# Rotary pairs: partner rows swapped by SBUF transfers in place of a second product, in two attention stages

### Which function is being tuned?

```python
# layer 0: 16 heads, rope dimension 32, head dimension 8, latent rank 32
kv_c = x @ W_kv
kv_c = kv_c * rsqrt(mean(kv_c * kv_c, -1) + 1e-6) * g_kv   # the key norm factor, one for each token
q_c = x @ W_q
k_content, v, q_content = heads(kv_c @ W_kdec, 8), heads(kv_c @ W_vdec, 8), heads(q_c @ W_qdec, 8)
k_rope, q_rope = heads(x @ W_krope, 32), heads(q_c @ W_qrope, 32)
rope = lambda y: y * cos + concatenate([-y[..., d2:], y[..., :d2]], -1) * sin
q = concatenate([q_content, rope(q_rope)], -1)
k = concatenate([k_content, rope(k_rope)], -1)
attn = softmax(where(causal, q @ k.T / sqrt(40), -inf))

# layer 1: 16 heads of 8, rope over all 8, with a relative bias of each head
q, k, v = heads(x @ Wq), heads(x @ Wk), heads(x @ Wv)
q, k = rope(q), rope(k)
```

### Which lines change?

The rotary dimensions of each head lie in pairs (0, d/2, 1, d/2+1, ...), in the weights and the tables. A rotary step makes one product; VectorE multiplies it with both tables (it reads the product twice), two transfers from SBUF to SBUF move every odd row to its even neighbour and back, and GpSimd adds the result. In the first attention four such products can be under way, the addition comes two steps later in GpSimd's order, and the steps are in a new order; the key norm factors are transposed and written to DRAM once in the opening and read back for each sequence, broadcast over the partitions. In the second attention the key comes ahead of the query, and the query is added one step later than before.

```diff
 def opening_stage(...):
-            pe.matmul(bank[6][:, :], fold["wqT"], fold["wqrot"], start=True, stop=True).then_inc(folded, 1)
...
+            sp.wait_ge(rkv_out, 1 + CREDIT)
+            sp.dma_start(rms_rows, rkv_rows[:, :]).then_inc(rms_stored, 16)
...
+            pe.wait_ge(rkv_ready, 1 + CREDIT)
+            pe.transpose(bank[3][0:TILES + 4, 0:P], rkv[:, :], ident).then_inc(rkv_turned, 1)
...
+class PairedNarrow(NarrowSteps):
+    def alloc_pairs(self, sb, sem, B, S):
+        B["tt"] = [sb(f"tt{i}", [P, 2, SEQ]) for i in range(self.turns)]
+        B["tr"] = [sb(f"tr{i}", [P, SEQ]) for i in range(self.turns)]
...
+    def multiply_tables(self, dve, core, B, PRE, j, table):
+        return dve.tensor_tensor(B["tt"][self.rank(j) % self.turns][:, :, :], over(PRE[:, 0:SEQ], [P, 2, SEQ], 1),
+                                 table.rearrange("p (a t) -> p a t", a=2), ALU.mult)
+
+    def swap(self, sp, B, S, seq, j):
+        k = self.rank(j) % self.turns
+        sp.wait_ge(S[self.out_of(j)], self.nth_out(seq, j) + CREDIT)
+        for odd in range(2):
+            sp.dma_start(every_other(B["tr"][k][:, :], odd), every_other(B["tt"][k][:, 1, :], 1 - odd)
+                         ).then_inc(S[f"swapped{k}"], 16)
+
+    def add_swapped(self, pool, B, S, seq, j, dst):
+        r = self.rank(j)
+        k = r % self.turns
+        pool.wait_ge(S[f"swapped{k}"], 32 * (seq * (self.ropes // self.turns) + r // self.turns + 1) + CREDIT)
+        return pool.tensor_tensor(dst, B["tt"][k][:, 0, :], B["tr"][k][:, :], ALU.add).then_inc(S["rope_added"], 1)

 class RotaryNarrow(PairedNarrow):
-        self.kinds = ["q", "k", "v"]
+        self.kinds = ["k", "q", "v"]
...
-            pe.matmul(PRE[:, 0:SEQ], w(f"l1_w{k}"), B["xs"][b][:, :], start=True, stop=True)
-            return pe.matmul(PRE[:, SEQ:2 * SEQ], w(f"l1_w{k}rot"), B["xs"][b][:, :], start=True, stop=True)
+            return pe.matmul(PRE[:, 0:SEQ], w(f"l1_w{self.kinds[j]}"), B["xs"][b][:, :], start=True, stop=True)
...
     def pool(self, pool, core, B, S, j, b, seq):
+        if j == 1:
             pool.wait_ge(S["k_ready"], seq + CREDIT)
+            self.add_swapped(pool, B, S, seq, 0, B["k"][:, 0, :])
+            pool.wait_ge(S["rope_added"], 2 * seq + 1 + CREDIT)
             self.spread(pool, core, B["kx"][b][:, :, :], B["k"][:, 0:1, :], core.const("heads8"), P, 4
                         ).then_inc(S["k_ready"], 1)
+        if j == 2:
+            self.add_swapped(pool, B, S, seq, 1, B["q"][b][:, 0, :])

 class LatentNarrow(PairedNarrow):
+    turns = 4
+    behind = 2
-        self.kinds = ["rms", "cq", "ck"] + ["q", "q", "k", "k"] * 2 + ["v"]
+        self.kinds = ["cq", "q", "q", "ck", "k", "k", "q", "q", "k", "k", "v", "v"]
...
+        def whole(seq):
+            sp.dma_start(B["rms"][:, :], rows[:, bass.ds(seq * SEQ, SEQ)].to_broadcast([P, SEQ])).then_inc(S["rms_in"], 16)
+            for j in ropes:
+                self.swap(sp, B, S, seq, j)
...
-            return pe.matmul(PRE[:, 0:SEQ], core.const("ones"), B["rms_diagonal"][b][:, :, :], start=True, stop=True)
...
-        pe.matmul(PRE[:, 0:SEQ], w, xs[:, :], start=True, stop=True)
-        return pe.matmul(PRE[:, SEQ:2 * SEQ], rot, xs[:, :], start=True, stop=True)
+        return pe.matmul(PRE[:, 0:SEQ], w, xs[:, :], start=True, stop=True)
...
     def pool(self, pool, core, B, S, j, b, seq):
+        r = j - self.behind
+        if r >= 0 and self.kinds[r] in ("q", "k"):
+            dst = B["q"][b] if self.kinds[r] == "q" else B["kx"][b]
+            self.add_swapped(pool, B, S, seq, r, dst[:, self.chunk(r), :])
```

More of the change, by code:

```diff
@@ L47, in rope_tables @@
     c, s = np.cos(emb).T, np.sin(emb).T.copy()
-    s[: dim // 2] *= -1.0
-    one = np.concatenate([np.full((content, SEQ), through, np.float32), c], 0)
-    two = np.concatenate([np.zeros((content, SEQ), np.float32), s], 0)
+    s[dim // 2:] *= -1.0
+    pairs = np.arange(dim).reshape(2, dim // 2).T.reshape(-1)
+    one = np.concatenate([np.full((content, SEQ), through, np.float32), c[pairs]], 0)
+    two = np.concatenate([np.zeros((content, SEQ), np.float32), s[pairs]], 0)
     pad = np.zeros((P, 2, SEQ), np.float32)
@@ L394, in act_flip, with opening_stage @@
                            banks[k % 2][:, :], ACT.Copy).then_inc(flip_out, 1)
-def opening_stage(core, ctx, F, rkv, next_weights=()):
+def opening_stage(core, ctx, F, rkv, rkv_rows, rms_rows, rms_stored, next_weights=()):
     nc, X, XT, bank = core.nc, core.X, core.XT, core.bank
@@ L415, in opening_stage @@
         mean_ready, std_ready = sem("mean_ready"), sem("std_ready")
+        rkv_ready, rkv_turned, rkv_out = sem("rkv_ready"), sem("rkv_turned"), sem("rkv_out")
         sem("credits")
         all_fold, at, fold = weight(core, 0, "l0_fold"), 0, {}
-        for name, rows, cols in (("wqT", 64, 128), ("wqall", 64, 640), ("wqrot", 64, 512), ("wkvT", 32, 128), ("wkdec", 32, 128),
+        for name, rows, cols in (("wqT", 64, 128), ("wqall", 64, 640), ("wkvT", 32, 128), ("wkdec", 32, 128),
                                  ("wvdec", 32, 128), ("gkv", 32, 1)):
@@ L465, in _ @@
                 pe.wait_ge(x_loaded[g * LOADS // GROUPS], 16 + CREDIT)
-                if g >= 5:
-                    pe.wait_ge(folded_out, g - 4 + CREDIT)
+                if g in (5, 7):
+                    pe.wait_ge(folded_out, (g - 3) // 2 + CREDIT)
                 for t in range(G):
@@ L489, in _ @@
             act.activation(std[:, :], rkv[:, 0:TILES], ACT.Sqrt).then_inc(std_ready, 1)
+            act.wait_ge(rkv_turned, 1 + CREDIT)
+            act.activation(rkv_rows[:, :], bank[3][0:TILES + 4, 0:P], ACT.Copy).then_inc(rkv_out, 1)
         @block.vector
@@ L501, in _ @@
             dve.wait_ge(folded, 2 + CREDIT)
-            dve.tensor_copy(F["qrot"][:, :], bank[6][:, :]).then_inc(folded_out, 1)
-            dve.wait_ge(folded, 3 + CREDIT)
             dve.tensor_copy(F["q"][:, 0:P], bank[7][:, 0:P])
@@ L511, in _ @@
             dve.wait_ge(std_ready, 1 + CREDIT)
-            dve.reciprocal(rkv[:, 0:TILES], std[:, :])
+            dve.reciprocal(rkv[:, 0:TILES], std[:, :]).then_inc(rkv_ready, 1)
 class Narrow:
@@ L739, in _ @@
                 load_weights(core, sp, k)
-            steps.sync(sp, core, B, S, all_quads, at_quad, in_loop, NQ)
+            steps.sync(sp, core, B, S)
         @block.tensor
@@ L963, in step @@
                     if steps.roped and steps.kinds[j] in "qk":
-                        dve.wait_ge(S["rope_added"], seq * steps.ropes + max(steps.rank(j) - 1, 0) + CREDIT)
+                        dve.wait_ge(S["rope_added"], seq * steps.ropes + max(steps.rank(j) - steps.turns + 1, 0) + CREDIT)
                     if first:
@@ L1175, in copy_x, with sync @@
         pass
-    def sync(self, sp, core, B, S, all_quads, at_quad, in_loop, NQ):
+    def sync(self, sp, core, B, S):
         pass
@@ L1202, in spread, with every_other @@
                                   ALU.mult)
-class RotaryNarrow(NarrowSteps):
-    roped = True
+def every_other(tile, odd):
+    whole = tile
+    step, rows = whole.ap[0]
+    return bass.AP(whole.tensor, whole.offset + odd * step, [[2 * step, rows // 2], *[list(d) for d in whole.ap[1:]]])
+class PairedNarrow(NarrowSteps):
+    roped = True
+    def alloc_pairs(self, sb, sem, B, S):
+        B["tt"] = [sb(f"tt{i}", [P, 2, SEQ]) for i in range(self.turns)]
+        B["tr"] = [sb(f"tr{i}", [P, SEQ]) for i in range(self.turns)]
+        for i in range(self.turns):
+            S[f"swapped{i}"] = sem(f"swapped{i}")
+    def multiply_tables(self, dve, core, B, PRE, j, table):
[12 more added lines that the diff above has]
+        return pool.tensor_tensor(dst, B["tt"][k][:, 0, :], B["tr"][k][:, :], ALU.add).then_inc(S["rope_added"], 1)
+class RotaryNarrow(PairedNarrow):
     ropes = 2
+    turns = 2
     def __init__(self, stage, hd):
-        self.kinds = ["q", "k", "v"]
+        self.kinds = ["k", "q", "v"]
         self.engine = ["dve"] * 3
@@ L1219, in alloc @@
         B["kx"] = [sb(f"kx{i}", [P, 4, SEQ]) for i in range(2)]
-        B["tt"] = [sb(f"tt{i}", [P, 2, SEQ]) for i in range(2)]
+        self.alloc_pairs(sb, sem, B, S)
     def wait_q_and_k(self, pe, S, seq, q):
@@ L1226, in wait_q_and_k, with sync @@
         pe.wait_ge(S["rope_added"], 2 * (seq + 1) + CREDIT)
+    def sync(self, sp, core, B, S):
+        for j in range(2):
+            self.swap(sp, B, S, 0, j)
+        with sp.Fori(0, BATCH) as i:
+            for j in range(2):
+                self.swap(sp, B, S, i + 1, j)
     def pe(self, pe, core, B, S, PRE, j, b, seq):
@@ L1230, in pe @@
         if self.kinds[j] in "qk":
-            k = self.kinds[j]
-            pe.matmul(PRE[:, 0:SEQ], w(f"l1_w{k}"), B["xs"][b][:, :], start=True, stop=True)
-            return pe.matmul(PRE[:, SEQ:2 * SEQ], w(f"l1_w{k}rot"), B["xs"][b][:, :], start=True, stop=True)
+            return pe.matmul(PRE[:, 0:SEQ], w(f"l1_w{self.kinds[j]}"), B["xs"][b][:, :], start=True, stop=True)
```

(100 more changed lines are left out.)

### What does the profiler show before the change?

How to read it: one execution, slowest core, us unless ns; L and a number is a source line. 1 busy time by engine, 2 the same in 40 slices (tenths; PEclk the granted TensorE clock), 3 DMA queues, 4 the chain that set the end, 5 groups by cost and what they waited for, 6 DMA issues and landing times. The chain is left out here.

```text
span 2649.2 us, 72210 instructions
## 1 busy us (share of the span) xinstructions
PE 2314.2 (87%) x21404; PEld 1817.0 (69%) x21404; DVE 1822.2 (69%) x8013; ACT 1445.2 (55%) x3445; POOL 1353.3 (51%) x1540
## 2 busy tenths in 40 slices
PE   7999999698999809799997999589979999999986
PEld 5777777365777608577775777467757777777755
DVE  4777777566899726478885799656646777777646
ACT  2444444224788606477774566355546666666614
POOL 4787877002777443488782656233314544444501
PEclk9999999898999959899998999799989999999978
DMA  2000000331000116400001000000000000000001
GB/s 77 3 0 0 0 0 0 103 79 70 2 0 0 51 33 195 120 3 0 0 0 42 2 1 0 0 2 1 0 24 2 1 0 0 0 0 0 0 0 33
DMA packets 44039, 55.98 MB, mean 21 GB/s; under 512 B 6800, under 2 KB 29417, under 8 KB 43564
## 3 DMA queue, kind: packets, MB, share of 16 engines
q1 hardware_dynamic: 41580, 49.37, 6.5%
q0 software_dynamic: 2304, 4.79, 0.5%
HBM read 47.11 MB, written 9.74 MB: 21 GB/s over the span
## 5 line engine op out<-in xcount | busy, mean ns | idle before, releaser
L1120 POOL TENSOR_TENSOR a_sm<-a_sm,a_top 128x512 f32<-128x512 f32 x512 | 520.5, 1040 | 165.8 <-DVE a_top L910 165.8
L910 DVE CUSTOM_DVE_ANT_0 a_sm<-bank,cst 128x128 f32<-128x128 f32 (+1 forms) x1024 | 296.6, 353 | 101.0 <-PE bank L769 86.4
L1037 ACT ACTIVATE a_pr<-a_sm 128x512 f32<-128x512 f32 x512 | 313.6, 629 | 88.0 <-POOL a_sm L1120 48.8
L2948 POOL TENSOR_TENSOR a_pr<-a_sm,a_rden 128x512 f32<-128x512 f32 x192 | 197.1, 1048 | 228.2 <-DVE a_rden L2734 227.8
L783 PE MATMUL bank<-cst,a_pr 128*128 128x128 f32 x2304 | 307.8, 277 | 1.3 <-ACT a_pt L1047 1.1
L1047 ACT ACTIVATE a_pt<-bank 128x512 f32<-128x512 f32 x432 | 240.4, 591 | 123.2 <-PE bank L783 120.4
L783 PEld LDWEIGHTS bank<-cst,a_pr 128*128 128x128 f32 x2304 | 258.3, 142 | 29.9 <-issue 18.7
L2708 DVE CUSTOM_DVE_ANT_0 a_sm<-bank,cst 128x256 f32<-128x256 f32 (+1 forms) x512 | 149.8, 353 | 52.4 <-PE bank L2592 45.1
L803 PEld LDWEIGHTS bank<-a_pt,a_v 128*32 128x32 f32 x4608 | 117.7, 110 | 92.0 <-issue 70.8
L803 PE MATMUL bank<-a_pt,a_v 128*32 128x128 f32 x4608 | 155.6, 276 | 11.4 <-issue 5.3
L910 DVE CUSTOM_DVE_ANT_0 a_sm<-bank,bias 128x256 f32<-128x256 f32 (+1 forms) x512 | 146.2, 353 | 26.4 <-PE bank L769 23.6
(11 more groups left out here) (492 smaller groups left out, 5930.9 us busy)
## 6 DMA issues: line engine op xcount, KB each, us to landing
f_w<-in_l_w SPq DMA_DIRECT2D x40, 256.0 KB, 3.2
f_spread<-gate_rows SPq DMA_DIRECT2D x16, 512.0 KB, 7.9
W<-in_l_w SPq DMA_DIRECT2D x2, 2048.0 KB, 9.6
x_sorted<-in_l_blank SPq DMA_DIRECT2D x4, 660.0 KB, 7.6
f_xin<-x_sorted SPq DMA_DIRECT2D x10, 264.0 KB, 3.5
X<-in_x SPq DMA_DIRECT2D x4, 512.0 KB, 7.6
bias<-bias_rows SPq DMA_DIRECT2D x1, 2048.0 KB, 8.2
X<-y_rows SPq DMA_DIRECT2D x8, 256.0 KB, 5.1
```

The lines of the kernel that those rows point to most:

```text
L910: ins = dve.tensor_tensor_reduce(sm[j][:, m * kw:(m + 1) * kw], sbank[j][:, m * kw:(m + 1) * kw], mk, 1.0, 3.0e38, ALU.add, ALU.min, top[: ...
L1037: act.activation(pr[j][:, :], sm[j][:, :], ACT.Exp, scale=-1.0).then_inc(S["probs"], 1)
L1120: pool.tensor_tensor(whole, whole, top[:, qt, a:a + m].unsqueeze(2).to_broadcast([P, m, kw]), ALU.subtract).then_inc(S["shifted"], 1)
L2948: pool.tensor_tensor(pr[j][:, :].rearrange("p (h k) -> p h k", k=kw), sm[q % 2 * 4 + j][:, :].rearrange("p (h k) -> p h k", k=kw), rden[:, ...
```

### What were the times without the change?

| | |
|---|---|
| time, median of 3 runs | 2651.15 us (2651.12 to 2651.44) |
| span of the profiled execution | 2649.2 us |
| PE busy | 2314.2 us (87%) |
| DVE busy | 1822.2 us (69%) |
| ACT busy | 1445.2 us (55%) |
| POOL busy | 1353.3 us (51%) |
| mean granted TensorE clock | 0.948 |

### What was expected?

The prediction took TensorE to set the pace in the projection steps of both attentions. It summed 2651 - 50 (first attention) + 4 (opening and first sequences), with no gain in the second attention, to 2605 us, between 2588 and 2634.

### Did it help?

Run time went down by 0.86%.

| | before | after |
|---|---|---|
| median | 2651.3 us (2651.12 to 2653.18) | 2628.23 us (2627.19 to 2632.4) |
| ratio | | 0.9914, 95% interval 0.9900 to 0.9928 |
| span of the profiled execution | 2649.2 us | 2626.6 us |
| first attention, first to last scores | 407.5 us | 379.9 us |
| second attention, first to last scores | 253.75 us | 261.2 us |

The kernel is 23 us faster, 0.9%. The two stages are read from the timeline of TensorE, from the start of the first slot's scores to that of the last (44.00 to 451.50 before and 43.57 to 423.49 after; 641.50 to 895.25 and 611.81 to 873.01). The first attention gave 27.6 us, the second took 7.5 us, and the rest of the program gave 2.5 us: 27.6 - 7.5 + 2.5 = 22.6 us, the difference of the spans.

A forecast was written before the change was run, and what follows sets the result against it.

The forecast's parts named there:

- The work removed: First attention, TensorE: eight second products of 0.43 us and a key-factor product of 0.70 us at most go, about 4.1 us a sequence.
- I count on 3.1 us a sequence: First attention: of about 4.1 us removed from TensorE per sequence, 3.1 us comes out, 50 us in all.
- The swaps: First attention: GpSimd must wait for swaps but takes them up two steps later, so most of that should be hidden.
- a late swap: GpSimd stops in each slot; 48 first-attention slots grow half a microsecond, second attention loses 10 us: 2685 us; slower 0.10.
- a second step that failed: Second attention: two products, 0.87 us a sequence or 14 us, go, but scores wait for the query's addition; no gain.
- The edges: Opening loses one product, gains a DRAM round trip; swaps lengthen both first sequences: 4 us more.

### Why was the prediction right in direction and wrong in size?

The kernel became 23 us faster where 46 us were forecast (2651.3 to 2628.2 us; the forecast was 2605 us). The direction and the work taken from TensorE were read rightly; how much of that work comes out, in both attentions, was not.

**The work removed.** The prediction counted eight second products of 0.43 us and one product for the key factors, 4.1 us of TensorE in each sequence of the first attention. Nine products at 0.43 us are 3.9 us, and the timelines show them gone. The trace of before had shown the first attention bound by TensorE, 49.6 of 50 us busy, and that was right.

**The step that failed** is "I count on 3.1 us a sequence" in the first attention. A sequence went from 26.03 to 24.10 us (every other one from 26.2 to 24.2), so 1.93 us came out, and over the stage 27.6 us instead of 50. The prediction saw that VectorE and GpSimd would be near nine tenths busy and took a flat quarter off. The loss doesn't come from a share of busy time but from a chain, slot by slot:

| slot | products removed | TensorE's work removed | before | after | came out |
|---|---|---|---|---|---|
| 0 | 1 | 0.43 us | 7.92 us | 7.48 us | 0.44 us |
| 1 | 4 | 1.7 us | 9.25 us | 8.10 us | 1.15 us |
| 2 | 4 | 1.7 us | 8.87 us | 8.52 us | 0.35 us |

(The slots are differences of the starts of the scores in the timeline of TensorE. The products removed are net, since the steps are in a new order; in every other sequence slot 2 takes some 0.14 us more, before and after.) TensorE has one product less in each rotary step, but VectorE still multiplies 512 columns in it, 0.69 us before and 0.68 us after in the mean: it reads the one product twice. Between the scores of slot 1 and those of slot 2 stand VectorE's masks, four such multiplications, a reciprocal and a norm, 5.68 us without a gap; the next scores need the norm and also the bank that holds the last step's product. In slot 2 the last product needs a bank that VectorE hasn't yet multiplied out of, and TensorE waits 0.74 us. While TensorE makes the scores, VectorE stands idle for 1.8 us at the start of slot 2. **So the main cause of the smaller gain is that the first attention changed its limit: once TensorE's second products were gone, VectorE's chain between two scores set two slots of three.** That was tried: with each multiplication halved on VectorE, and the work of TensorE and GpSimd and the transfers as they were, a sequence fell from 24.10 to 23.14 us and the kernel to 2611.5 us. Slots 1 and 2 gave back 1.3 us of the 2.0 us that had not come out, and slot 0 took 0.4 us with a new wait for GpSimd's copy of the next input; the rest of the 2.0 us is traced to no single wait. With the norm moved ahead of the last multiplication, and no work dropped, the kernel took 2630.2 us, no gain, because the scores then waited 0.53 us for that multiplication's bank: the chain has two ends, and moving one is not enough. That run doesn't separate the order of VectorE's work from its amount; what speaks against the amount is that VectorE was idle for 57.2 of 290 us in the kernel after.

The Trainium skill, VectorE: DVE Perf Modes, section "The TRN2 errata — SBUF-src ops pay a fixed extra latency per instruction", gives an fp32 tensor_tensor addition over N elements of a row as (N + 151) / 0.96 ns, measured there at 691 ns for 512. The multiplications of this case, which read one input from PSUM, agree: 0.68 to 0.69 us for 128x512, and 0.42 us for 128x256 in the kernel with the halved multiplication, where an estimate by that formula gives 424 ns.

**The swaps.** The prediction held most of their latency to be hidden, and named a late swap as the way to end slower. They were hidden: GpSimd waited 2.5 us for them in 290, and without any transfer of rows the first attention still took 24.1 us a sequence and the second 16.6. A transfer of 64 rows landed 1.9 us after its issue in the median. The Trainium skill, DMA: Bandwidth & Descriptors, section "Anatomy of one DMA — SWDGE (gpsimd) path", gives a fixed cost of about 2.0 us for a DMA on GpSimd's path. The transfers here are issued by SyncE, and their 1.9 us lies near that figure.

**The second attention** is a second step that failed. The prediction put it at no gain, since the query's addition would come at the end of the slot ahead of its scores. The mechanism was right and its size too small, since the two sides were never set against each other. The rows that it read would have given a loss. In the trace of before GpSimd ended that slot's work 0.68 us after TensorE had begun the next scores (707.45 against 706.77). With the addition of 0.73 us behind it those scores come about 1.4 us later, against 0.87 us of products removed: an estimate of 0.5 us lost a sequence, 8 us in all. The stage went from 253.75 to 261.2 us, 7.5 us slower, although TensorE lost 0.87 us of work in each sequence. TensorE waits 0.95 us a sequence for that addition, which stands behind two shifts in GpSimd's order, and 0.4 us for a norm. Putting the stage back alone brought 253.8 us; adding the query one slot earlier, still from a single product but without its transfer, brought 251.55 us, and the kernel to 2613.8 us.

**The edges.** The prediction added 4 us for the opening's way through DRAM and the longer first sequences. No row stood behind the 4 us. Outside the two stages the program became 2.5 us shorter instead: the scores of the first attention began 0.43 us earlier (43.57 against 44.00), the way between the two stages was 1.7 us shorter and what follows the second 0.4 us; why, no run shows. The longer first sequences lie inside the stage: the first three of the first attention became only 2.8 us shorter together (77.1 to 74.2 us), where 1.93 us each would be 5.8. Without transfers of rows, in one run, they took 72.7 us, so about half of the missing 3.0 us came from the swaps. In the sum the term for the edges missed by 6.5 us the other way and, by luck, hid a part of the two misses above.

### What carries over to other kernels?

When work leaves the engine that sets the pace, follow the chain from one of its starts to the next through the other engines, slot by slot, and compare that chain with the time the slot will have left; the busy shares alone gave 3.1 us a sequence where 1.93 came out. Ask which bank the freed engine needs next and who still reads it, and look for the second wait that ends just before the one that the profile names: here the two ended 0.3 us apart. A step that becomes a round trip must also find its place in the order of the engine that takes it up: the same addition made TensorE wait 0.95 us a sequence behind two shifts and not at all ahead of them.

### What did the runs show of the hardware?

- A multiplication that reads 256 columns of PSUM twice through a broadcast costs VectorE as much as one that reads 512 different ones: 0.68 us in the mean of 170, against 0.69 us in the mean of 136 in the first attention of the kernel before.
- Transfers between rows of SBUF cost this loop no time once it ran. The first attention moved 16 of them a sequence, 64 KB each; the DMA engines' share rose from 0.00 to 0.15 (0.02 without them), and the sequence took 24.1 us with them and without. The line of the kernel after on its issues (tile, engine, count, KB each, median us to landing):

```profile
a_tr<-a_tt SPq DMA_DIRECT2D x340, 64.0 KB, 1.9
```
